# Three buffers of x, its transfers spread over blocks, a new pace, and a new order in the first tile of a fused attention, MLP and expert kernel

## The diff under test

- x and the result have three buffers in place of two. To make room, three work tiles of the retrieval share one.
- x of tile i+2 is loaded one part at a time in blocks 24 to 27 of tile i (tile 1: in blocks 1 to 4 of tile 0), and the four stores of a tile are issued in blocks 3, 4, 5 and 6 of the next, where all four stood in block 3.
- The query weights (or, for the second batch, keys and values) and the output weights of the next attention are sent for in the first pieces of the retrieval that runs before it.
- `BEGIN` goes from 30 to 22, `RATE` from 1.2 to 1.3; flip costs 1.9 (1.4), pause 1.8 (1.2), and a pause is put before the output projection. The first split of the query weights comes after the centring, where it stood before it.
- In tile 0: the projections of keys and values are split up and placed between the scores; the second norm's roots are taken row by row between the output projections; the `w2` splits come between and behind the flips; two banks alternate for the turned probabilities; the first block's weights are split before the similarity matmuls; ScalarE waits for the bias rows just before the first query projection.

```diff
--- before.py
+++ after.py
@@ -25,7 +25,7 @@
 NV = len(PAIRS) * P
 STAGES = 3
 ROOMS = 3
-BEGIN = 30
+BEGIN = 22
 CLEARS = 8
 NB = FB + EB
 BLOCKS = NST * NB
@@ -35,10 +35,10 @@
 NORM_STEPS = 2
 RET_STEPS = 27
 RET_COST = [2.1, 2.1, 1.5, 1.9, 2.1, 1.1, 2.5, 1.9, 1.9]
-COST = {"load": 0.2, "keys": 1.5, "vals": 2.0, "stats": 1.0, "root": 0.8, "centre": 0.8, "wq": 1.4, "flip": 1.4, "q": 1.6, "pause": 1.2,
+COST = {"keys": 1.5, "vals": 2.0, "stats": 1.0, "root": 0.8, "centre": 0.8, "wq": 1.4, "flip": 1.9, "q": 1.6, "pause": 1.8,
         "score": 1.0, "soft": 1.8, "turn": 0.9, "pv": 1.0, "wo": 0.8, "out": 1.9, "w2": 0.8, "sim": 0.8}
 CREDIT = {MLP: 1.0, EXPERT: 0.8}
-RATE, FIRST_RATE = 1.2, 1.7
+RATE, FIRST_RATE = 1.3, 1.7
 
 
 ORDER = ([(MLP, j) for j in range(FB)] + [(EXPERT, j) for j in range(EB)]) * NST
@@ -47,11 +47,11 @@
 
 def attention_pieces(i):
 
-    out = [("load", i)]
+    out = []
     if i and i % (NST // B) == 0:
         out += [("keys", i), ("vals", i)]
     out += [("stats", i, 0, t) for t in range(TT)]
-    out += [("root", i, 0), ("wq", i, 0)] + [("centre", i, 0, t) for t in range(TT)] + [("wq", i, 1)]
+    out += [("root", i, 0, 0, TT)] + [("centre", i, 0, t) for t in range(TT)] + [("wq", i, 0), ("wq", i, 1)]
     out += [("flip", i, 0, t) for t in range(TT)]
     out.append(("pause", i))
     out += [("q", i, g) for g in range(KD)]
@@ -72,11 +72,20 @@
         out.append(("pv", i, m))
         if done == NC - 1 and len(wo) > 1:
             out.append(wo.pop(0))
-    out += wo
-    out += [("out", i, t) for t in range(TT)]
-    out += [("root", i, 1), ("w2", i, 0), ("centre", i, 1, 0), ("centre", i, 1, 1), ("w2", i, 1), ("centre", i, 1, 2),
-            ("flip", i, 1, 0), ("centre", i, 1, 3), ("flip", i, 1, 1), ("w2", i, 2), ("flip", i, 1, 2), ("w2", i, 3),
-            ("flip", i, 1, 3), ("pause", i)]
+    out += wo + [("pause", i)]
+    if i == 0:
+        for t in range(TT):
+            out.append(("out", i, t))
+            if t:
+                out.append(("centre", i, 1, t - 1))
+            out.append(("root", i, 1, t, t + 1))
+        out += [("flip", i, 1, 0), ("centre", i, 1, TT - 1), ("flip", i, 1, 1), ("w2", i, 0), ("flip", i, 1, 2), ("w2", i, 1),
+                ("flip", i, 1, 3), ("w2", i, 2), ("w2", i, 3)]
+    else:
+        out += [("out", i, t) for t in range(TT)]
+        out += [("root", i, 1, 0, TT), ("w2", i, 0), ("centre", i, 1, 0), ("centre", i, 1, 1), ("w2", i, 1),
+                ("centre", i, 1, 2), ("flip", i, 1, 0), ("centre", i, 1, 3), ("flip", i, 1, 1), ("w2", i, 2),
+                ("flip", i, 1, 2), ("w2", i, 3), ("flip", i, 1, 3), ("pause", i)]
     out += [("sim", i, t) for t in range(TT)]
     return out
 
...
@@ -213,7 +222,7 @@
         weights_in = [sem(f"weights_in{i}") for i in range(ROOMS)]
         stage1_in = [sem(f"stage1_in{i}") for i in range(STAGES)]
         stage2_in = [sem(f"stage2_in{i}") for i in range(STAGES)]
-        x_in, out_out = [sem(f"x_in{i}") for i in range(2)], [sem(f"out_out{i}") for i in range(2)]
+        x_in, out_out = [sem(f"x_in{i}") for i in range(3)], [sem(f"out_out{i}") for i in range(3)]
 
 
         ident = sb("ident", [P, P])
...
@@ -281,20 +290,25 @@
         top = sb("top", [P, 2 * HT])
         index = sb("index", [P, 2 * HT], u32)
         index_f = sb("index_f", [P, 2 * HT])
-        cand = sb("cand", [P, HC])
         pos = sb("pos", [P, HT], u32)
         axes = sb("axes", [P, 2 * HT], u32)
-        picked = sb("picked", [P, 2 * HT, TOP])
         chosen = sb("chosen", [P, 2 * HT])
         best, row, expert, gap, seen = (sb(n, [P, HT]) for n in ("best", "row", "expert", "gap", "seen"))
         total, inv = sb("total", [P, H]), sb("inv", [P, H])
-        same, part = sb("same", [P, HT, HT], bf16), sb("part", [P, HT, HT])
+        same, work = sb("same", [P, HT, HT], bf16), sb("work", [P, HT * HT])
+        part = work[:, :].rearrange("p (a b) -> p a b", a=HT)
+        picked = work[:, 0:2 * HT * TOP].rearrange("p (a b) -> p a b", b=TOP)
+        cand = work[:, 2 * HT * TOP:2 * HT * TOP + HC]
 
         def probs_of(i, t):
             return last_probs[:, :] if t == TT - 1 else z_plain[i % 2][:, t * NS:(t + 1) * NS]
 
         def norm_at(i, half, t):
             return ((i * 2 + half) * TT + t) * NORM_STEPS
+
+        def roots_at(i, half, t):
+
+            return 1 + half * (t + 1) if i == 0 else 1 + TT + 2 * (i - 1) + half + 1
 
 
         planes = []
...
@@ -419,24 +437,30 @@
             def flat(w):
                 return w.rearrange("p k d -> p (k d)")
 
-            def load(i):
-
-                if i > 1:
-                    sp.wait_ge(out_out[i % 2], 16 * TT * (i // 2))
-                for t in range(TT):
-                    sp.dma_start(xt[i % 2][:, t, :], x_v[i][:, t, :]).then_inc(x_in[i % 2], 16)
-                if i % (NST // B) == 0:
-                    sp.wait_ge(kv_out, 32)
-                    load_plane(i, "keys", kv_dram[:, 0:NS])
-                    load_plane(i, "vals", kv_dram[:, NS:NS + NV])
-                else:
-                    load_plane(i, "wq", flat(wqT))
+            def load_x(i, t):
+                if i > 2:
+                    sp.wait_ge(out_out[i % 3], 16 * TT * (i // 3))
+                sp.dma_start(xt[i % 3][:, t, :], x_v[i][:, t, :]).then_inc(x_in[i % 3], 16)
+
+            def retrieve(i, t, j):
+
+                if i + 1 < NST and j == 0 and t < 2:
+                    if (i + 1) % (NST // B) == 0:
+                        if t == 0:
+                            sp.wait_ge(kv_out, 32)
+                            load_plane(i + 1, "keys", kv_dram[:, 0:NS])
+                        else:
+                            load_plane(i + 1, "vals", kv_dram[:, NS:NS + NV])
+                    elif t == 0:
+                        load_plane(i + 1, "wq", flat(wqT))
+                    else:
+                        load_plane(i + 1, "wo", flat(woT))
 
             def vals(i):
                 load_plane(i, "wq", flat(wqT))
 
             def q(i, g):
-                if g == 0:
+                if g == 0 and i % (NST // B) == 0:
                     load_plane(i, "wo", flat(woT))
 
             def soft(i, t):
@@ -445,7 +469,11 @@
                         sp.wait_ge(w2_out, 16)
                     load_plane(i, "w2", w2_dram)
 
-            pieces_of = {"load": load, "vals": vals, "q": q, "soft": soft}
+            def store(i, t):
+                sp.wait_ge(result_summed, i * TT + t + 1)
+                sp.dma_start(out_v[i][:, t, :], xt[i % 3][:, t, :]).then_inc(out_out[i % 3], 16)
+
+            pieces_of = {"vals": vals, "q": q, "soft": soft, "retrieve": retrieve}
 
             def beside(todo):
                 for key in todo:
@@ -486,20 +514,22 @@
                             fill_weights(q_)
                         if FB - 1 <= n % NB < FB - 1 + CLEARS and i + 2 < NST:
                             clear(i + 2, n % NB - FB + 1)
-                        if n % NB == 3 and i:
-                            store(sp, i - 1)
+                        if 3 <= n % NB < 3 + TT and i:
+                            store(i - 1, n % NB - 3)
+                        if 1 <= n < 1 + TT:
+                            load_x(1, n - 1)
+                        if NB - 2 * TT <= n % NB < NB - TT and i + 2 < NST:
+                            load_x(i + 2, n % NB - NB + 2 * TT)
                     beside(todo)
-            store(sp, NST - 1)
-            for s in range(2):
-                sp.wait_ge(out_out[s], 16 * TT * (NST // 2))
-
-        def store(sp, i):
             for t in range(TT):
-                sp.wait_ge(result_summed, i * TT + t + 1)
-                sp.dma_start(out_v[i][:, t, :], xt[i % 2][:, t, :]).then_inc(out_out[i % 2], 16)
+                store(NST - 1, t)
+            for s in range(3):
+                sp.wait_ge(out_out[s], 16 * TT * len(range(s, NST, 3)))
 
         def tensor_program(pe):
-            def prepare(b_):
+            def keys_of(b_):
...
@@ -507,6 +537,8 @@
                         last = pe.matmul(bank[g][:, 0:S], wraw["k"][:, k, g * P:(g + 1) * P], cT[:, k, b_, :],
                                          start=k == 0, stop=k == KD - 1)
                     last.then_inc(pre_pe, 1)
+
+            def vals_of(b_):
                 pe.wait_ge(mat_in["v"], 16)
                 if b_:
                     pe.wait_ge(pre_dve, dve_at["v", b_ - 1])
@@ -563,15 +595,17 @@
                       True, True).then_inc(scored, 1)
 
             def turn(i, c):
-                n = min(P, NS - c * P)
-                if c:
+                n, b = min(P, NS - c * P), turn_bank(i, c)
+                if c == 0:
+                    pe.wait_ge(exped, (i + 1) * TT * KD)
+                elif i:
                     pe.wait_ge(turned_low, i * NC + c)
-                else:
-                    pe.wait_ge(exped, (i + 1) * TT * KD)
+                elif c > 1:
+                    pe.wait_ge(turned_low, c - 1)
                 for t in range(TT):
```

(147 more changed lines are left out.)

## The computation

```python
def _layernorm(x, axis=-1, eps=1e-05):
    m = jnp.mean(x, axis=axis, keepdims=True)
    v = jnp.var(x, axis=axis, keepdims=True)
    return (x - m) / jnp.sqrt(v + eps)
...
    def _L0_xattn_ref(queries, keys, values, Wq, bq, Wk, bk, Wv, bv, Wo, bo):
...
        q = (queries @ Wq.T + bq).reshape(B, L, H, E)
        k = (keys @ Wk.T + bk).reshape(B, S, H, E)
        v = (values @ Wv.T + bv).reshape(B, S, H, E)
        scores = jnp.einsum('blhe,bshe->bhls', q, k)
        attn = jax.nn.softmax(scores * scale, axis=-1)
        out = jnp.einsum('bhls,bshe->blhe', attn, v).reshape(B, L, H * E)
        return out @ Wo.T + bo
...
        q = (hidden_states @ Wq).reshape(b, t, 2, H, RET // 2)
        sim = jnp.einsum('btphn,hkpn->pbthk', q, keys)
        sc, ix = jax.lax.top_k(sim, KPH)
        sx, sy = (sc[0], sc[1])
        ixx, ixy = (ix[0], ix[1])
        all_sc = (sx[..., :, None] + sy[..., None, :]).reshape(b, t, H, KPH * KPH)
        all_ix = (ixx[..., :, None] * NKEYS + ixy[..., None, :]).reshape(b, t, H, KPH * KPH)
        scores, pk = jax.lax.top_k(all_sc, KPH)
        idx = jnp.take_along_axis(all_ix, pk, axis=-1)
        de = down_embed[idx]
        ue = up_embed[idx]
        w = jnp.einsum('btd,bthkd->bthk', hidden_states, de)
        w = jax.nn.silu(w) * jax.nn.softmax(scores, axis=-1)
        experts_states = jnp.einsum('bthk,bthkd->btd', w, ue)
        mlp = jax.nn.silu(hidden_states @ Wg + bg) * (hidden_states @ Wu + bu) @ Wd + bd
        return mlp + experts_states
...
    x = x + _L0_xattn_ref(_layernorm(x, axis=-1), ctx_1024, ctx_1024, ...)
    x = x + _L0_ffn_ref(_layernorm(x, axis=-1), ...)
```

## Where the time went without the edit

| | before |
|---|---|
| median of 3 runs | 2598.77 us (2590.42 to 2599.09) |
| the profiled execution's time | 2600.55 us |
| its span | 2599.3 us |
| mean granted TensorE clock | 0.962 |
| TensorE matmul busy | 2342.9 us (90%) |
| VectorE busy | 1684.4 us (65%) |
| ScalarE busy | 1207.8 us (46%) |
| GpSimd busy | 1231.7 us (47%) |
| loads of x, 32 of 256 KB, issue to landing | 7.0 us median |
| stores of the result, 32 of 256 KB, issue to landing | 10.3 us median |

### Its profile

How to read it: one execution, slowest core, us unless ns; L and a number is a source line. 1 busy time by engine, 2 the same in 40 slices (tenths; PEclk the granted TensorE clock), 3 DMA queues, 4 the chain that set the end, 5 groups by cost and what they waited for, 6 DMA issues and landing times.

```text
span 2599.3 us, 31269 instructions
## 1 busy us (share of the span) xinstructions
PE 2342.9 (90%) x10216; PEld 1879.6 (72%) x10216; DVE 1684.4 (65%) x3784; ACT 1207.8 (46%) x2590; POOL 1231.7 (47%) x1105
## 2 busy tenths in 40 slices
PE   5677899999999899989999779998899978999979
PEld 4455678777787678877787557876778766787867
DVE  4569556965679456975579355794567755588434
ACT  2434544447444644547344363444634445444323
POOL 2027741677137731677117760177512773137720
PEclk9789999999999999999999889999999989999989
DMA  3515344563457334673248742587335873258843
GB/s 131 203 40 104 66 117 130 117 135 70 131 136 148 71 81 145 130 173 74 84 141 122 117 65 82 156 125 113 78 110 133 125 100 69 77 107 125 93 103 105
DMA packets 160512, 288.19 MB, mean 111 GB/s; under 512 B 49246, under 2 KB 49246, under 8 KB 156766
## 3 DMA queue, kind: packets, MB, share of 16 engines
q1 hardware_dynamic: 127582, 285.61, 50.8%
q0 software_dynamic: 32768, 0.59, 1.0%
HBM read 240.76 MB, written 45.00 MB: 110 GB/s over the span
## 4 chain that ended last, share of the span: by engine, by line
PE 42%; DVE 19%; POOL 12%; ACT 11%; issue 8%; DMA 6%; SPq 1%; ACTq 0%; DVEq 0%; POOLq 0%
PE bank L344 13%; PE bank L346 13%; PE bank L345 13%; POOL routing L1180 12%; ACT plain L1052 3%; DMA out<-xt 2%; PE bank L341 2%; DMA plane<-in_wqT 2%; DVE first0L L925 1%; ACT L1105 1%; ACT last_probs L1052 1%; DVE first1L L925 1%; DVE gate L944 1%; ACT L1052 1%; DVE mx L773 1%
## 5 line engine op out<-in xcount | busy, mean ns | idle before, releaser
L1180 POOL DMA_INDIRECT routing<-share,place x1024 | 1129.3, 1103 | 735.0 <-DVE place L893 378.7
L344 PE MATMUL bank<-zT,first0H 128*128 128x512 f32 x768 | 314.0, 409 | 66.9 <-DVE first0L L925 57.0
L344 PE MATMUL bank<-zT,first1H 128*128 128x512 f32 x768 | 313.2, 408 | 25.8 <-DVE gate L939 21.1
L345 PE MATMUL bank<-zT,first0H 128*128 128x512 f32 x768 | 308.0, 401 | 0.0
L346 PE MATMUL bank<-zT,first0L 128*128 128x512 f32 x768 | 307.9, 401 | 0.0
L346 PE MATMUL bank<-zT,first1L 128*128 128x512 f32 x768 | 307.3, 400 | 0.0
L345 PE MATMUL bank<-zT,first1H 128*128 128x512 f32 x768 | 306.9, 400 | 0.0
L1172 POOL TENSOR_TENSOR xt<-xt,bd_row 128x512 f32<-128x512 f32 x32 | 51.3, 1612 | 522.8 <-DVE zn L717 499.1
L1113 ACT ACTIVATE hid1H<-gate 128x512 fp32r<-128x512 f32 x128 | 81.0, 633 | 373.2 <-PE bank L346 220.3
L1113 ACT ACTIVATE hid0H<-gate 128x512 fp32r<-128x512 f32 x128 | 81.0, 633 | 323.0 <-PE bank L346 140.6
L344 PEld LDWEIGHTS bank<-zT,first0H 128*128 128x128 f32 x768 | 148.4, 193 | 105.8 <-issue 62.6
(11 more groups left out here) (157 smaller groups left out, 4995.1 us busy)
## 6 DMA issues: line engine op xcount, KB each, us to landing
stage<-in_mlp SPq DMA_DIRECT2D x128, 512.0 KB, 7.5
stage<-in_experts SPq DMA_DIRECT2D x256, 256.0 KB, 2.8
routing<-zero SPq DMA_DIRECT2D x64, 512.0 KB, 4.5
stage<-in_mlp SPq DMA_DIRECT2D x128, 256.0 KB, 8.4
dense<-routing SPq DMA_DIRECT2D x128, 256.0 KB, 3.4
routing<-share,place POOLq DMA_INDIRECT x1024
xt<-in_x SPq DMA_DIRECT2D x32, 256.0 KB, 7.0
plane<-in_wqT SPq DMA_DIRECT2D x8, 1024.0 KB, 10.3
```

Source lines behind the costliest of these rows:

```text
L344: pe.matmul(o, lH, rH, start=start, stop=False)
L345: pe.matmul(o, lH, rL, start=False, stop=False)
L1180: g_.indirect_dma_start(out=table[i], out_offset=bass.IndirectOffsetOnAxis(ap=place[i % 2][:, t, k:k + 1], axis=0), in_=share[i % 2][:, t, ...
```

## Expected

The loop over tiles was taken as bound by TensorE, losing time at tile boundaries, mainly to late x. Terms 41 + 13 + 13 + 13 - 5 = 75 us gave 2524 us, range 2480 to 2568 us.

## Timing with the edit

The kernel now needs 3.2% less time.

| | before | after |
|---|---|---|
| median | 2598.93 us (2590.42 to 2603.88, 4 runs) | 2515.04 us (2506.66 to 2519.5, 4 runs) |
| ratio | | 0.9677 (95% interval 0.964 to 0.9713) |
| span of the profiled execution | 2599.3 us | 2515.6 us |
| mean granted TensorE clock | 0.962 | 0.973 |
| TensorE matmul busy | 2342.9 us | 2328.9 us |

A forecast was written before the change was run, and what follows sets the result against it.

The forecast's parts named there:

- 41 us from x: At tile boundaries: a third buffer and x sent for in expert blocks remove 41 of 43.8 us of TensorE's waits.
- 13 us in the last tile: In the last tile: TensorE's 13.2 us wait for weight splits should go, as attention begins 8 half-steps earlier and denser.
- 13 us back from the granted clock: After stalls at tile boundaries: the granted clock, 0.84 after the longest, recovers, giving 13 us over all boundaries.
- 13 us in the first tile: In the first tile: dropping the bias-row wait, spread projections, row-wise roots and an earlier first split give some 13 us.
- 5 us lost because a denser order leaves VectorE no room: Where retrieval runs, VectorE is busy 62.92 of 65 us; a faster pace makes bubbles there, some 5 us.
- The stated way of ending slower: Denser retrieval and softmax overload VectorE in every tile; TensorE stalls 10 to 15 us per tile: 2625 us; slower 0.03.

## Review

### Why the prediction was right, and where it was wrong

The forecast was 2524 us (2480 to 2568); 2515.04 us was measured. The main cause of the 84 us is that the attention of the next tile now finds its inputs there when it begins: x, through the third buffer and loads half a tile ahead, and the attention's weights (called planes below), sent for during the retrieval before. In the kernel before, SyncE stood up to 15.4 us in front of the load of x until the stores had landed, and TensorE stalled up to 18.1 us. With the early x put alone into the kernel before, it took 2546.05 us against 2582.35 (ratio 0.987). That is 36 of the 81 to 83 us that the whole change gains on such a chip (33 us by the ratio, with an interval of 22 to 45 us). The rest needs several parts together, as the medians on two chips with before at 2582 to 2584 us show:

| | old pace | new pace |
|---|---|---|
| x late, planes late | 2582 to 2584 | 2631 |
| x early, planes late | 2546 | 2565 |
| x early, planes early, stores spread, first tile new | 2537 | 2501 |

The new pace costs 49 us with nothing early, shows no gain with x early (19 us more by the medians, but with overlapping intervals), and saves 36 us with all early. It asks for the inputs sooner, so each one that is late costs more. Of the 64 us between 2565 and 2501, 10 lie in the first tile by one profile of each (its results begin to be summed at 510.4 and 500.6 us). The early planes are worth some 29 us by a comparison on another chip, below. How the remainder divides between planes and stores was not separated.

Point by point:

- **41 us from x: right in mechanism, near in size.** Alone it gave 36 us. TensorE's waits for the weight splits fell from 57.0 to 17.6 us in that run, and to 14.8 us in the changed kernel.
- **13 us in the last tile, said to come from experts' weights queued behind the last scatters: near in size, wrong in what is waited for.** The wait fell from 13.2 to 3.8 us and the last tile from 225.6 to 211.9 us. With the old pace in the changed kernel it was back at 15.8 us, so the new pace is what shortened it. GpSimd's last scatter starts 129.9 us after the results of tile 6 begin to be summed before (2498.8 us), and 117.0 us after (2415.7 us). But the last experts' weights sent for ahead of the scatters' end had landed by 2480.6 us, and their splits stood on VectorE behind the product with the routing weights, for which VectorE waited 18.6 us: the last scatter landed at 2503.4 us and the first routing weights at 2507.3 us.
- **13 us back from the granted clock, which had fallen behind the stalls: right, by one profile of each kernel.** TensorE's matmuls were busy 14.0 us less (2342.9 to 2328.9) for the same 10216 instructions, and the mean granted clock rose from 0.962 to 0.973. The other 70 us are idle time of TensorE (256.4 us of the span before, 186.7 us after).
- **13 us in the first tile, from dropping a wait for bias rows, spreading the projections and an earlier first split: the term that was sized worst; 2.3 us came.** The first wait did fall, from 18.6 to 11.4 us. But the small transfers of the values then start at 52.1 in place of 39.2 us, the output weights stand behind them in SyncE's queue and are sent for at 110.0 in place of 98.9 us, and TensorE waits 19.1 us for their splits where it waited 3.3. The similarity matmuls still begin 5.3 us earlier (150.1 to 144.8 us), the first block 7.2 us earlier (165.8 to 158.6 us) and the second expert block 10.5 us earlier (377.1 to 366.6 us). There the lead is lost: the third expert block begins 3.0 us earlier (387.1 to 384.1 us), because the experts' routing weights are not there yet. GpSimd takes 182.6 us from the first to the last scatter of the tile before and 184.9 us after, and the last one starts at 368.7 and 363.2 us. It is not the pace: with the old pace in the changed kernel the second expert block began at 364.7 us and the third at 385.1 us, against 376.0 and 386.1 us with the early x alone in the kernel before, on the same chip, so a lead of 11.3 us became 1.0. Single profiles of the same start-up code differ by up to 6 us in when the similarity matmuls begin (145.5 to 150.3 us in five kernels with the old order, 139.0 to 145.1 in six with the new), so 2.3 us is not a firm size. I had followed TensorE, VectorE and ScalarE through the first tile, and neither SyncE nor GpSimd.
- **5 us lost because a denser order leaves VectorE no room: wrong in sign for the loop as a whole.** Of the tiles behind the first, only tile 1 got slower (300.3 to 307.0 us). In tiles 2 to 6 TensorE's waits sum to 59 us with the new pace and 77 us with the old, all else as changed but for the place of a value projection, which left the median where it was (2501.11 and 2501.1 us). By what mechanism the denser order waits less there was not isolated.
- **The step that was missing: the weight planes.** The sum treated their early loads as part of x. They are a wait of their own, hidden behind that for x: once x was early, the query weights, sent for behind four stores, took 19.45 us and came last. Taking the early planes out of the changed kernel (2569.51 us) was 29 us worse than putting its stores back in one block (2540.52 us) on the same chip, and ScalarE's waits for the planes in the loop over tiles were 39.1 us in the first of these and 0.5 us in the second. The chain of waits of the kernel before showed it: 23.59 us of stores and then 18.96 us of query weights at one boundary. I read the first and not the second.

The terms that were too small (pace and planes) and too large (first tile) partly cancelled, so it is in part luck that 75 us of forecast stand beside 84 measured. The stated way of ending slower, an overload of VectorE by the denser pace, was not seen. The kernel did end slower with the pace alone, at 2631.39 us, but there VectorE waited 96.5 us for x.

Open stay the worth of spreading the stores, by what the wide spread of the kernel with x, pace and planes comes (2547.24 to 2577.36 us), and some 15 us on the slower chip between that kernel (2555.19 us) and that which also has the first tile's new order and the later split of the query weights (2540.52 us), of which only 7 us lie in the first tile.

### What to carry to other kernels

When several inputs of a stage are sent for by one queue behind one wait, only the first shows in the list of waits. Follow the chain of waits past the end of the first transfer and move all of them early together. A change of pace is to be judged with the transfers already early: the same pace here cost 49 us, showed no gain or saved 36 us, by what was in place. When a stage starts earlier, look at what it will meet next: in the first tile a lead of 10.5 us came down to 3.0 us at the first experts, whose routing weights stood behind 185 us of scatters. In a start-up phase, write down the issuing engine's queue like that of a compute engine, since 50 small transfers of about 0.8 us each and 16 clears of 1.1 us decided when a 1 MB load could start.

### What the runs showed of the hardware

- The kernel before took 2566 to 2597 us on two chips, 2590 to 2604 us on a third and 2635 to 2674 us on a fourth. On the fourth, 512 KB loads of the MLP's weights landed in 10.1 us (median) in the kernel with early planes, in place of 7.1 to 8.0 in all kernels on the first three. The changed kernel with its stores in one block had a ratio of 0.958 there, further from 1 than any run on the faster chips.
- A 1 MB load of the query weights landed in 7.1 to 8.0 us (medians of the kernels that send for it in the retrieval) and in up to 21.3 us just behind 1 MB of stores at a tile boundary; on the fourth chip it took up to 22.3 us there though the stores were spread.
- 128 scatters of one tile's routing weights took GpSimd 182.6 to 196.3 us from the first to the last in the kernel before, with 1.10 us busy for one in the mean.
- The kernel with early x and new pace but late planes spread from 2547.74 to 2576.76 us over nine runs, where the one with the old pace, on another chip, stayed within 2541.98 to 2556.15 over four.
